# Overflow tiles of a mixture-of-experts layer run ahead of the main tiles, from buffers of their own

### Which function is being tuned?

```python
# x: 8 sequences of 256 tokens, 256 wide (2048 tokens); f32
x = x + attention(layernorm(x))          # 16 query heads, one key/value head, rotary, causal
# second half: 64 experts, 8 per token, F = 128
h      = layernorm(x)
probs  = softmax(h @ router_weight.T)
top_v, top_i = top_k(probs, 8)
comb   = zeros(T, 64); comb[t, top_i] += top_v
for each expert e:
    gate, up = split(h @ w_gu[e].T)
    out += comb[:, e:e+1] * ((silu(gate) * up) @ w_d[e].T)
x = x + out
```

### What does the change do?

The overflow tiles get their own row, weight, probability and output buffers (`xt_o`, `w_o`, `pcol_o`, `y_o`, eight of each) and their own semaphores; the on-chip buffers `xtT`, `gate`, `hid` and the PSUM banks stay shared. They run first. Their loads wait for the scatters of all batches but the last, whose rows always lie in the main tiles. SyncE issues the first eight overflow loads, then waits for the last batch's scatters and issues the row loads of the first eight main tiles, then the rest of the overflow loads. TensorE starts on the main tiles when VectorE and ScalarE have passed the overflow stage (`over_done`). The first adds of the main tiles to each accumulator wait for the overflow adds to it. The string of dummy matmuls ahead of the stage shrinks from 38 to 8 and no longer waits for a scatter.

```diff
-WARM_START, WARM_ROTARY, WARM_STEP, WARM_ROOT, WARM_UNITS = 22, 10, 3, 24, 38
+WARM_START, WARM_ROTARY, WARM_STEP, WARM_ROOT, WARM_UNITS = 22, 10, 3, 24, 8
...
+        w_o = sb("w_o", [P, NB, WCOLS])
+        xt_o = sb("xt_o", [OW, NB, ROW])
+        pcol_o = sb("pcol_o", [OW, NB])
+        y_o = sb("y_o", [OW, NB, D])
...
+        def run_over_first(m, n_over, eng, load, up, down, q=0, j=None):
+            j = m if j is None else j
+            if load is not nothing and (not isinstance(m, int) or m < OVER):
+                with eng.If(n_over > m):
+                    load(m, q, j, n_over)
...
+        def run_over(eng, n_over, load=nothing, up=nothing, down=nothing, between=nothing):
             for m in range(NB):
+                run_over_first(m, n_over, eng, load, up, down)
+            between()
             with eng.Fori(0, GROUPS) as group:
                 with eng.If(n_over > group * (SKIP * NB) + (NB - 2)):
                     with eng.Fori(0, SKIP) as k:
                         q = group * SKIP + k + 1
                         with eng.If(n_over > q * NB - 2):
                             for j in range(NB):
-                                extra(q * NB + j, q, j)
+                                run_over_first(q * NB + j, n_over, eng, load, up, down, q, j)
...
         @block.sync
+            for t in range(NT):
+                sp.wait_ge(sent[0][t], B // 2 * TOPK * 16)
+                sp.wait_ge(sent[1][t], (B // 2 - 1) * TOPK * 16)
...
+            def load_over(n, q, j, n_over):
+                own_weights = j in SP_LOADS or isinstance(n, int) and n < AHEAD
+                r0 = sp.value_load(table[0:1, bass.ds(n + OV_ROW, 1)], min_val=0, max_val=E * REGION - OW)
+                wait(sp, added_o[j], q * 16)
+                sp.dma_start(xt_o[:, j, :], rows[bass.ds(r0, OW), :]).then_inc(x_o_loaded[j], 16)
                 if own_weights:
+                    e = sp.value_load(table[0:1, bass.ds(n + OV_E, 1)], min_val=0, max_val=E - 1)
+                    wait(sp, down_o_ready, n - (NB - 1))
+                    load_over_weights(sp, e, j)
...
+            def first_main():
+                for t in range(NT):
+                    sp.wait_ge(sent[1][t], B // 2 * TOPK * 16)
+                for m in range(NB):
+                    load(m, 0, m)
+            run_over(sp, over_count(sp), load=load_over, between=first_main)
+            run_main(sp, load=load, started=True)
...
         @block.gpsimd
+            def down_over(n, q, j):
+                pool.wait_ge(y_o_ready, n + 1)
+                back = LAST_ADD[j]
+                wait(pool, added_o[(j - back) % NB], (q + 1 if j >= back else q) * 16)
+                pool.sem_inc(pool_go, 1)
+                nc.gpsimd.indirect_dma_start(
+                    acc[ACC_OF[j]], bass.IndirectOffsetOnAxis(ap=xt_o[:, j, ID:ID + 1].bitcast(U32), axis=0),
+                    y_o[:, j, :], None, compute_op=ALU.add).then_inc(added_o[j], 16)
...
+                if isinstance(n, int) and n < 3:
+                    for j_o in range(NB):
+                        if ACC_OF[j_o] == ACC_OF[j]:
+                            with pool.If(n_over > j_o):
+                                pool.wait_ge(added_o[j_o], (n_over + (NB - 1 - j_o)) // NB * 16)
...
-            run_phase2(pool, down=down)
+            run_over(pool, n_over, down=down_over)
+            run_main(pool, down=down)
...
         @block.tensor
-            pe.wait_ge(sent[1][0], B // 2 * TOPK * 16)
             keep_warm(WARM_UNITS)
...
-            run_phase2(pe, load, up, down)
+            run_over(pe, over_count(pe), load_over, up_over, down_over)
+            pe.wait_ge(over_done, 2)
+            run_main(pe, load, up, down)
```

More of the change, by code:

```diff
@@ L41 @@
 WCOLS = 2 * 2 * F + D
-OVER = max(min(k * ((T - SLOTS) // P), (T * TOPK - k * SLOTS + k * (P - 1)) // P) for k in range(1, E + 1))
+OW = 128
+OVER = max(min(k * ((T - SLOTS) // OW), (T * TOPK - k * SLOTS + k * (OW - 1)) // OW) for k in range(1, E + 1))
 NB = 8
@@ L206, in moe_block @@
         summed = [sem(f"summed{half}") for half in range(2)]
+        w_o_loaded = [sem(f"w_o_loaded{j}") for j in range(NB)]
+        x_o_loaded = [sem(f"x_o_loaded{j}") for j in range(NB)]
+        added_o = [sem(f"added_o{j}") for j in range(NB)]
+        xtT_o_in, xtT_o_ready, pcol_o_ready = sem("xtT_o_in"), sem("xtT_o_ready"), sem("pcol_o_ready")
+        gu_o_ready, gate_o_ready, hid_o_ready = sem("gu_o_ready"), sem("gate_o_ready"), sem("hid_o_ready")
+        down_o_ready, y_o_ready, over_done = sem("down_o_ready"), sem("y_o_ready"), sem("over_done")
+        pe_go = sem("pe_go")
         block = ctx.enter_context(nc.Block())
@@ L337, in run_phase1 @@
                 do(keep_odd, p, 5)
[L339 to L351, removed]
-            for m in range(NB):
[L354 to L373, removed]
@@ new lines, in run_over_first @@
+        def run_over_first(m, n_over, eng, load, up, down, q=0, j=None):
[3 more added lines that the diff above has]
+                    load(m, q, j, n_over)
+            if up is not nothing and (not isinstance(m, int) or m >= 1):
+                with eng.If(n_over > m - 1):
+                    up(m - 1, q if j >= 1 else q - 1, (j - 1) % NB)
+            if down is not nothing and (not isinstance(m, int) or m >= 2):
+                with eng.If(n_over > m - 2):
+                    down(m - 2, q if j >= 2 else q - 1, (j - 2) % NB)
@@ L379, in run_phase2, with main_tile, run_main @@
                             for j in range(NB):
-                                extra(q * NB + j, q, j)
-        def adds_before(q, j, nsub):
-            return q * (16 * NT) if nsub == NT else (q - E // NB) * 16 + E // NB * 16 * NT
+                                run_over_first(q * NB + j, n_over, eng, load, up, down, q, j)
+        def main_tile(m, q, j, load, up, down):
+            if not isinstance(m, int) or m < E:
+                load(m, q, j)
+            if not isinstance(m, int) or 1 <= m <= E:
+                up(m - 1, q if j >= 1 else q - 1, (j - 1) % NB)
+            if not isinstance(m, int) or 2 <= m:
+                down(m - 2, q if j >= 2 else q - 1, (j - 2) % NB)
+        def run_main(eng, load=nothing, up=nothing, down=nothing, started=False):
+            for m in range(NB):
+                if not started:
+                    main_tile(m, 0, m, load, up, down)
+            with eng.Fori(1, E // NB) as q:
+                for j in range(NB):
+                    main_tile(q * NB + j, q, j, load, up, down)
+            for m in range(E, E + 2):
+                main_tile(m, m // NB, m % NB, load, up, down)
         def rows_of(dram, r0, n):
@@ L391, in load_weights, with load_over_weights, over_count @@
             eng.dma_start(w_sb[:, j, :], wexpert[bass.ds(e * P, P), :]).then_inc(w_loaded[j], 16)
+        def load_over_weights(eng, e, j):
+            eng.dma_start(w_o[:, j, :], wexpert[bass.ds(e * P, P), :]).then_inc(w_o_loaded[j], 16)
+        def over_count(eng):
+            return eng.value_load(table[0:1, N_OVER:N_OVER + 1], min_val=0, max_val=OVER)
         @block.sync
@@ L435, in _ @@
             sp.wait_ge(table_ready, 1)
[L437 to L458, removed]
-                if own_weights:
-                    wait(sp, down_ready, n - (NB - 1))
-                    load_weights(sp, e, j)
@@ L464, in _ @@
-            run_phase2(sp, load=load)
+            for t in range(NT):
+                sp.wait_ge(sent[0][t], B // 2 * TOPK * 16)
+                sp.wait_ge(sent[1][t], (B // 2 - 1) * TOPK * 16)
+            sp.wait_ge(zero_stored, (2 * ((T + PAD) // PAD) + 1 + E) * 16)
+            def load_over(n, q, j, n_over):
[3 more added lines that the diff above has]
+                sp.dma_start(xt_o[:, j, :], rows[bass.ds(r0, OW), :]).then_inc(x_o_loaded[j], 16)
+                if own_weights:
+                    e = sp.value_load(table[0:1, bass.ds(n + OV_E, 1)], min_val=0, max_val=E - 1)
+                    wait(sp, down_o_ready, n - (NB - 1))
+                    load_over_weights(sp, e, j)
@@ new lines, in load @@
+            def load(n, q, j):
+                r0 = sp.value_load(table[0:1, bass.ds(n + MAIN, 1)], min_val=0, max_val=E * REGION - SLOTS)
+                wait(sp, added[j], q * 16 * NT)
+                sp.dma_start(xt[:, j, :, :], rows_of(rows, r0, NT)).then_inc(x_loaded[j], 16)
+                if not (isinstance(n, int) and n < NB):
+                    wait(sp, down_ready, n - (NB - 1))
+                    load_weights(sp, n, j)
+            def first_main():
+                for t in range(NT):
+                    sp.wait_ge(sent[1][t], B // 2 * TOPK * 16)
+                for m in range(NB):
+                    load(m, 0, m)
@@ L512, in _, with down @@
             pool.wait_ge(zero_stored, (2 * ((T + PAD) // PAD) + 1 + E) * 16)
-            def down(n, q, j, nsub):
-                pool.wait_ge(y_dve, n + 1)
-                if nsub == NT:
-                    pool.wait_ge(y_act, n + 1)
```

(129 more changed lines are left out.)

### What did one profiled run look like?

One profiled execution on the slowest core, in us unless ns is written; L12 is line 12 of the kernel. 1 busy time (PEld: TensorE's weight loads), 2 busy tenths in 40 slices (PEclk: granted clock), 3 DMA queues, 4 the chain that ended last, 5 costly groups with the idle time before them and its releaser, 6 DMA issues.

```text
span 647.0 us, 12719 instructions
## 1 busy us (share of the span) xinstructions
PE 503.4 (78%) x3181; PEld 361.2 (56%) x3181; DVE 287.3 (44%) x910; ACT 276.9 (43%) x695; POOL 394.8 (61%) x336
## 2 busy tenths in 40 slices
PE   6899999899998977168988887878888886777700
PEld 2456657466555644027877666766776664655600
DVE  3577888888878854301322322222222222233300
ACT  2587777768675742003433333333333332122100
POOL 1302235675858677752878787887787786754630
PEclk9999999999999988568989999998989989799755
DMA  9922455849476797636999999999999999999667
GB/s 287 336 59 84 130 176 161 249 153 274 165 226 212 206 302 250 230 115 170 204 247 263 230 275 244 265 247 267 231 252 258 264 239 249 238 236 260 116 121 155
DMA packets 93373, 139.84 MB, mean 216 GB/s; under 512 B 9488, under 2 KB 77328, under 8 KB 92816
## 3 DMA queue, kind: packets, MB, share of 16 engines
q1 hardware_dynamic: 62416, 88.11, 43.8%
q0 software_dynamic: 28752, 45.30, 35.2%
q10 hardware_dynamic: 2160, 5.90, 2.7%
HBM read 70.07 MB, written 73.40 MB: 222 GB/s over the span
## 4 chain that ended last, share of the span: by engine, by line
DMA 29%; PE 25%; issue 14%; DVE 11%; POOL 9%; DVEq 5%; ACT 3%; SPq 1%; POOLq 1%; ACTq 1%
DMA acc<-y,xt 13%; DMA xt<-rows 8%; PE psS L1107 6%; DMA out_dram<-y,xt 4%; POOL acc L523 4%; PE psS L921 4%; POOL rows L504 3%; DVE neg_max L692 3%; PE psS L939 2%; PE psM L998 2%; DMA out_dram<-acc 2%; PE psM L1098 2%; POOL out_dram L523 2%; DMA rows<-row_sb,slot_ix 2%; PE psS L925 2%
## 5 line engine op out<-in xcount | busy, mean ns | idle before, releaser
L523 POOL DMA_INDIRECT acc<-y,xt x114 | 176.9, 1552 | 63.4 <-issue 29.1
L1107 PE MATMUL psS<-xtT,w_sb 128*128 128x256 f32 (+1 forms) x712 | 160.2, 372 | 0.7 <-issue 0.4
L504 POOL DMA_INDIRECT rows<-row_sb,slot_ix x128 | 123.5, 965 | 44.6 <-issue 44.3
L1107 PEld LDWEIGHTS psS<-xtT,w_sb 128*128 128x128 f32 x712 | 124.9, 204 | 15.4 <-issue 3.2
L877 DVE TENSOR_TENSOR hid<-gate,psS 128x256 f32<-128x256 f32 (+1 forms) x89 | 34.1, 384 | 181.1 <-ACT gate L663 179.6
L1098 PE MATMUL psM<-consts_sb,xt 128*128 128x128 f32 x306 | 52.4, 288 | 57.1 <-DMA xt<-rows 56.8
L558 ACT ACTIVATE probs<-psS,neg_max 128x128 f32<-128x128 f32 (+1 forms) x256 | 84.8, 445 | 19.1 <-DVE neg_max L692 19.0
L648 ACT COPY xtT<-psM 128x512 f32<-128x512 f32 (+1 forms) x89 | 46.7, 526 | 104.9 <-PE psM L1098 103.7
L1098 PEld LDWEIGHTS psM<-consts_sb,xt 128*128 128x128 f32 x306 | 35.1, 144 | 83.6 <-DMA xt<-rows 58.3
L523 POOL DMA_INDIRECT out_dram<-y,xt x39 | 60.6, 1554 | 28.8 <-DVE y L883 17.2
L663 ACT ACTIVATE gate<-psS 128x256 f32<-128x256 f32 (+1 forms) x89 | 31.4, 353 | 108.2 <-PE psS L1107 95.7
(11 more groups left out here) (130 smaller groups left out, 579.3 us busy)
## 6 DMA issues: line engine op xcount, KB each, us to landing
w_sb<-wexpert SPq DMA_DIRECT2D x74, 384.0 KB, 5.3
rows<-zeros SPq DMA_DIRECT2D x64, 321.0 KB
xt<-rows SPq DMA_DIRECT2D x64, 321.0 KB, 4.5
w_sb<-wexpert ACTq DMA_DIRECT2D x15, 384.0 KB, 5.4
acc<-zeros SPq DMA_DIRECT2D x18, 256.0 KB
out_dram<-acc POOLq DMA_DIRECT2D x4, 1024.0 KB, 9.6
xt<-rows SPq DMA_DIRECT2D x25, 160.5 KB, 4.1
x_sb<-x SPq DMA_DIRECT2D x8, 256.0 KB, 3.3
```

The costliest lines, as they stand in the source:

```text
L504: nc.gpsimd.indirect_dma_start(rows, bass.IndirectOffsetOnAxis(ap=slot_ix[:, par, t, k:k + 1], axis=0), row_sb[:, par, t, :], None).then_i ...
L523: nc.gpsimd.indirect_dma_start(acc[ACC_OF[j]], bass.IndirectOffsetOnAxis(ap=xt[:, j, a, ID:ID + 1].bitcast(U32), axis=0), y[:, j, a, :], N ...
L1107: last = mm(psG[j % 2][:, gu * SLOTS:gu * SLOTS + nsub * P], w_sb[:, j, c * 2 * F + gu * F:c * 2 * F + (gu + 1) * F], xtT[:, j % 2, c, 0:n ...
```

### How fast was the old version?

| what | value |
|---|---|
| median of three runs | 648.59 us |
| profiled execution: time / span | 649.22 us / 647.0 us |
| busy: TensorE matmul, GpSimd, VectorE, ScalarE | 78%, 61%, 44%, 43% |
| indirect scatters of rows (line 504) | 128 of 965 ns |
| indirect adds (line 523), to `acc1`/`acc2` and to `out` | 114 of 1552 ns and 39 of 1554 ns |
| row loads `xt<-rows` | 64 of 321 KB (main), 25 of 160.5 KB (overflow) |
| expert weight loads `w_sb<-wexpert` | 74 + 15 of 384 KB |

### What happened to the run time?

Run time went up by 0.65%.

The changed kernel takes 652.74 us (median of 19 runs) against 648.53 us for the kernel before (19 runs): a ratio of 1.0065, interval 1.004 to 1.0089. It is slower by about 4 us, where 644 us was forecast. In the profiled executions the span grew from 647.0 to 652.0 us.

A forecast was written before the change was run, and what follows sets the result against it. GpSimd's indirect adds were taken as the bound: 288 + 25 x 2.6 = 353 us, + 10.4 = 363.4, + 250.4 = 613.8 us against 617.4; with the tail 4 to 5 us gained, so 644 us, range 635 to 653.

The forecast's parts named there:

- The early start is worth 15 us: Start of the overflow stage: GpSimd can start overflow adds near 288 us, 15 us earlier than its first add before.
- The overflow stage takes 25 x 2.6 = 65 us: Overflow stage, moved to the front: 25 adds at 2.6 us each, from 288 us to 353 us.
- The strongest way to the other side: Overflow stage: eight main row loads starve overflow tiles to 3.0 us each, 10 us more, about 654 us; chance of slower 0.13.
- The seam costs 10.4 us: Between overflow and main adds: GpSimd idles 10.4 us, from the first main tile's transposes to its add, at 363.4 us.
- The main stage stays at 250.4 us: Main stage: the 128 main adds still take 250.4 us; the tail loses colliding loads, worth perhaps 1 us more.
- The sum of the prediction: End of the main adds: start, overflow stage, seam and main stage add to 613.8 us, against 617.4 us before.
- The overflow term: The overflow stage's part of the sum: 25 x 2.6 us after a start at 288 us, ending at 353 us.

### Why was the prediction wrong?

The cause of the measured 4 us: the change earns 14.9 us by starting the overflow tiles during the last scatters and 4.2 us in the main stage, and loses 24.0 us in two stretches in which GpSimd has nothing to add: 12.2 us within the overflow stage and 11.8 us between it and the main stage (the seam). At both an engine's instruction order, not the amount of work, holds the next tile. One is SyncE's queue, where eight main row loads stand ahead of the ninth overflow load: with them put behind all overflow loads the kernel took 644.37 us instead of 652.74 us (0.9942 instead of 1.0065 of the kernel before). The other is the seam, where VectorE and ScalarE first pass the conditions of overflow tiles that do not exist before they release TensorE: with the 25 tiles written out without conditions it took 641.46 us (0.991). With both it took 632.58 us, 2.2% under the kernel before.

- *The early start is worth 15 us.* Right. GpSimd's first add moved from 303.15 to 288.28 us. With both losses removed and only the early start taken away, the kernel took 653.35 us, and its first add came 14.68 us after the last scatter instead of 0.30 us. So the early start is what earns; the rest of the change, even without the two losses, gains nothing on balance (1.0057 of the kernel before).
- *The overflow stage takes 25 x 2.6 = 65 us, as at the end of the kernel before.* This is the step that failed. It took 76.0 us. The pace of the overflow tiles is 2.6 us in both places (the 19 adds from 316.48 to 362.77 us are 2.57 us apart); added to it is one stretch of 14.3 us from add to add. With the main row loads behind the overflow loads the stage took 64.4 us, so the term was right for a stage whose loads come in order. The prediction counted what the engines and the DMA must do, and did not follow SyncE's instruction order, which the diff shows: a wait for the last scatters and eight loads between overflow tiles eight and nine. With the eight loads elsewhere, the ninth overflow load was issued at 295.05 us instead of 305.66 us.
- *The strongest way to the other side: the eight main row loads starve the overflow tiles, 654 us.* The right place and nearly the right time, but the mechanism was wrong. It was put down to a slower pace of all overflow tiles (3.0 us each); what happened is one stop, and with the same bytes loaded later it was gone. That its 654 us lie near the measured 652.74 us is luck.
- *The seam costs 10.4 us, the time from transposes to add.* Close in size (11.8 us) by luck, and wrong in kind. The refill takes 9.8 us, but could overlap the last overflow adds; it did not, because VectorE passed conditions for 6.14 us and ScalarE for 4.83 us before they released TensorE, whose granted clock then stood at 0.50 for the first 2 us. Without conditions the clock stayed at 1.00 and the seam was 3.6 us, the landing of the last overflow add in the accumulator that the first main add also goes to. The prediction took the seam as given; more than two thirds of it could be removed.
- *What the conditions cost.* Not foreseen. They cost at the seam: with the loads in order, writing the tiles out took the seam from 13.5 to 3.6 us and left the overflow stage as long as it was (64.4 and 65.7 us). In the kernel before, where the overflow tiles come last, writing them out changed little: 648.57 us, a ratio of 0.9979 (0.9954 to 1.0004). There the conditions behind the last tile hide behind the landing of the last add.
- *The main stage stays at 250.4 us, with perhaps 1 us gained at its tail.* Right in direction, too small: it gained 4.2 us (246.2 us), 2.9 us of it over its last eight adds (13.0 us instead of 15.9 us from the first to the last of them), and stays at 244.5 to 247.0 us wherever the overflow tiles run ahead of it.

The sum of the prediction was 613.8 us for the end of the main adds. With the measured terms it is 613.8 + 0.3 (start) + 11.0 (overflow stage) + 1.4 (seam) - 4.2 (main stage) = 622.3 us, which is what the trace has. The overflow term alone turns the forecast gain into a loss.

One part of the change was not tried by itself: the string of dummy matmuls cut from 38 to 8. TensorE's granted clock was 0.76 from 288 to 302 us, against 0.89 from 288 to 303 us before. Since the overflow stage takes 64.4 us with its loads in order, and 63.8 us at the end of the kernel before, little of the loss can come from there.

On the price of the conditions the Trainium skill, page "Advanced Engine Details and Errata", section "Control Flow Timing", gives about 108 ns for a compare-and-branch and 51 ns for a plain one. Counted from the code, about 19 conditions and five loop branches lie behind VectorE's last overflow tile, an estimate by that page of 2.3 us. The trace has 6.14 us, and the measurement decides: the 15 conditions of the five tiles that its chain shows took 3.09 us, 0.21 us each and about twice the page's figure, and the loops and conditions around them 3.4 us.

### What carries over to other kernels?

When work is moved into an idle stretch, check two things beside the resources: the order of each queue that feeds it (here eight issues behind one wait in SyncE's order cost more than their bytes), and what the engines pass between the last instruction of one stage and the first of the next. Loops sized for the worst case cost little at the end of this kernel, where the last transfer lands meanwhile, and are paid in full at a seam that other engines wait on. A term taken from the old place holds for the new one only if its loads come in the same order.

### What did the runs show of the hardware?

- The last scatter of 128 rows, which took 2.62 us from issue to landing, took 6.49 us when overflow loads ran beside it (DMA share from 280 to 300 us 0.58 before, 0.96 after). With the overflow loads put behind the scatters, the last ten took a median of 2.6 us.
- SyncE needed 1.1 to 1.2 us from one row load to the next where it read the address from a table first: the eight main row loads took 9.71 us in the changed kernel (8.60 us with the overflow tiles written out; their own code has no conditions in either).
- VectorE took 0.21 us for each condition whose body it skipped (15 in 3.09 us).
- After 7.5 us without a matmul TensorE's granted clock was 0.50 for 2 us, and eight transposes took 1.94 us; with an idle time of 0.81 us in the same place it was 1.00 and they took 1.09 us.
- The first half of the kernel, with no edit in it, ended its last scatter between 286.2 and 292.3 us in these profiles. Stages are better compared from a common event than from the span's start.
